# The order of a latent attention on TensorE, sums of absolutes on GpSimd and a sum of squares on VectorE in an 8-core transformer kernel

**Profile.** The page is one execution under the profiler, slowest core; times in us unless marked ns, Lnnn a source line. Parts: engine busy times, 40 slices in busy tenths (PEclk is TensorE's granted clock), DMA queues, the critical chain, the costliest instruction groups (busy, mean ns, idle before and its releaser), DMA issues.

```text
span 131.1 us, 2625 instructions; the slowest of 8 cores (129.2 to 131.1 us)
## 1 busy us (share of the span) xinstructions
PE 120.5 (92%) x888; PEld 86.3 (66%) x888; DVE 83.5 (64%) x201; ACT 77.8 (59%) x193; POOL 58.8 (45%) x97
## 2 busy tenths in 40 slices
PE   6989895799969899899999999979999999999991
PEld 2345573664636777677676667557688888888880
DVE  0948960638686474578868854357569878878521
ACT  4437998019687834755645654157398687687230
POOL 5572999991970337369887989430000000000000
PEclk9999999658999999999999999999999999999999
DMA  4799999999999999999999992000000000000001
GB/s 119 194 330 282 343 335 321 320 331 346 329 342 352 329 329 296 334 328 328 326 332 358 332 311 92 0 5 2 0 2 0 0 0 0 5 0 0 0 0 40
DMA packets 6348, 25.21 MB, mean 192 GB/s; under 512 B 704, under 2 KB 1472, under 8 KB 6080
## 3 DMA queue, kind: packets, MB, share of 16 engines
q1 hardware_dynamic: 6048, 24.89, 57.8%
q10 hardware_dynamic: 288, 0.16, 0.5%
HBM read 24.92 MB, written 0.13 MB: 191 GB/s over the span
## 4 chain that ended last, share of the span: by engine, by line
PE 70%; POOL 7%; DMA 7%; DVE 7%; ACT 3%; issue 2%; SPq 1%; DVEq 0%
PE pair_bank L1277 17%; PE pair_bank L1302 11%; DMA w_raw<-w 7%; PE pair_bank L1129 5%; PE pair_bank L1186 4%; PE pair_bank L1222 4%; PE pair_bank L1146 4%; PE pair_bank L1213 4%; POOL mout L557 3%; PE pair_bank L1291 3%; PE pair_bank L1198 3%; PE pair_bank L1169 2%; PE pair_bank L1149 2%; PE pair_bank L889 2%; POOL mout L559 2%
## 5 line engine op out<-in xcount | busy, mean ns | idle before, releaser
L1566 DVE TENSOR_TENSOR act_u<-silu,pair_bank 128x256 f32<-128x256 f32 x16 | 6.7, 421 | 9.0 <-ACT silu L857 8.1
L857 ACT ACTIVATE silu<-pair_bank,rstd 128x256 f32<-128x256 f32 (+1 forms) x17 | 7.8, 464 | 6.8 <-PE pair_bank L1277 6.7
L625 POOL TENSOR_TENSOR own_cos<-own_cos,partner_sin 128x384 f32<-128x384 f32 x7 | 7.0, 999 | 10.1 <-DVE partner_sin L1501 10.1
L789 ACT ACTIVATE probs_all<-pair_bank,lneg 128x256 f32<-128x256 f32 x16 | 7.5, 472 | 5.1 <-DVE lneg L1509 5.1
L946 PE MATMUL pair_bank<-filler 128*128 128x512 bf16 x25 | 8.7, 507 | 1.3 <-POOL filler L515 1.3
L1129 PE MATMUL pair_bank<-hT,query_raw 128*128 128x128 f32 x64 | 8.6, 278 | 0.6 <-ACT hT L779 0.6
L418 POOL TENSOR_TENSOR own_low<-own_quads,w_high 128x256 fp32r<-128x256 f32 x12 | 8.8, 758 | 0.0
L867 ACT COPY actT<-pair_bank 128x256 f32<-128x256 f32 x16 | 6.0, 375 | 4.5 <-PE pair_bank L1291 3.6
L1129 PEld LDWEIGHTS pair_bank<-hT,query_raw 128*128 128x128 f32 x64 | 7.8, 192 | 1.0 <-issue 1.0
L715 ACT ACTIVATE probs_all<-masked,negmax 128x256 f32<-128x256 f32 x16 | 6.8, 496 | 1.9 <-DVE negmax L1377 1.7
L1509 DVE TENSOR_REDUCE lneg<-pair_bank 128x2 f32<-128x512 f32 x8 | 5.5, 690 | 3.8 <-PE pair_bank L1186 3.8
(11 more groups left out here) (244 smaller groups left out, 337.2 us busy)
## 6 DMA issues: line engine op xcount, KB each, us to landing
fold_raw<-experts SPq DMA_DIRECT2D x6, 768.0 KB, 21.3
fold_raw<-fold_w SPq DMA_DIRECT2D x8, 512.0 KB, 16.0
query_raw<-query_w SPq DMA_DIRECT2D x8, 448.0 KB, 20.4
own_quads<-experts SPq DMA_DIRECT2D x4, 768.0 KB, 20.3
query_raw<-experts SPq DMA_DIRECT2D x4, 768.0 KB, 17.1
w_raw<-w SPq DMA_DIRECT2D x2, 1024.0 KB, 11.2
w_raw<-experts SPq DMA_DIRECT2D x2, 768.0 KB, 17.7
par<-params SPq DMA_DIRECT2D x1, 640.0 KB, 15.8
```

The lines of the kernel that those rows point to most:

```text
L625: nc.gpsimd.tensor_tensor(own_cos[p % 2][:], own_cos[p % 2][:], partner_sin[p % 2][:], ALU.add).then_inc(roped, 1)
L789: last = nc.scalar.activation(probs[p % 4][:, j], pair_bank[scores_pair(p)][:, j, 0:T], ACT.Exp, bias=lneg[:, h:h + 1], accum_out=lsum[:, ...
L857: nc.scalar.activation(silu[n % 2][:, 0:w], bank[n % 4][:, 0:w], ACT.Silu, scale=rstd[:]).then_inc(silu_done, 1)
```

**Old kernel.**

| what | value |
|---|---|
| device time, median of 3 runs (lowest, highest) | 134.14 us (133.8, 134.43) |
| the profiled execution's own time | 132.91 us |
| span of its slowest core (all cores 129.2 to 131.1) | 131.1 us |
| busy: TensorE, VectorE, ScalarE, GpSimd | 120.5, 83.5, 77.8, 58.8 us |
| DMA, 10 to 75 us | 0.94 to 1.04 of the 16 engines' time in each 5 us |
| TensorE's granted clock | 1.00 but for 20 to 35 us (0.88, 0.50, 0.94) |
| latent attention on TensorE, first `heads` to last `output` | 43.2 to 84.8 us |
| router and experts | 84.8 us to the end |

**Reference program.**

```python
x = x + tanh(g_xattn[0]) * L0_xattn(layernorm(x), ctx)     # 16 heads of 16, 4 KV heads, causal softmax, w_out
x = x + tanh(g_ffn[0])   * L0_ffn(layernorm(x))            # 256 -> 1024 -> 256, quantised as below
x = x + tanh(g_xattn[1]) * L1_xattn(layernorm(x), ctx)     # latent attention, 16 heads
x = x + tanh(g_ffn[1])   * L1_ffn(layernorm(x))            # router, 64 experts, top 8, and a shared expert

def _weight_quant(w):
    scale = 1.0 / clip(mean(abs(w)), EPS, None)
    return clip(round(w * scale), -1.0, 1.0) / scale

def _L1_xattn_ref(hidden_q, kv_c, Wq, w_kc_q, w_kc_kv, W_qr, W_kr, Wo):
    q_hk = (hidden_q @ Wq.T).reshape(B, S, H, K)
    q_big = rope(einsum('bshk,hkq->bshq', q_hk, w_kc_q))
    kv_r = rope(kv_c)
    q_r = einsum('bshq,hqr->bhsr', q_big, W_qr)
    k_r = einsum('bld,hdr->bhlr', kv_r, W_kr)
    attn = softmax(einsum('bhsr,bhlr->bhsl', q_r, k_r))
    ctx_lat = einsum('bhsd,hkd->bhsk', einsum('bhsl,bld->bhsd', attn, kv_r), w_kc_kv)
    return ctx_lat.reshape(B, S, H * K) @ Wo.T
```

**Modification.**

- The tables LAG and the orders per step are replaced by explicit lists of (stage, pair) for each engine. `queries` and `reduced` are each cut in two by tile form, and the two parts stand apart in the list; the order within the accumulation of `reduced` follows the list. Three folds move into the list.
- The absolutes on GpSimd: half of an absolute is now x/2 - min(x, 0) instead of max(x, 0) - x/2, the two minima of w1's part come first, and the halving and the subtraction are done once on sums. ScalarE takes its absolutes at half scale, and the matmuls over the partial sums are two instead of three.
- The first attention's last two sets: both sets of sums come before both of values; the fold between the two matmuls with w_out goes behind them; VectorE's product with the inverse moves behind the last copy of turned probabilities. The sums for w2 move from behind the turned rows `aT` to ahead of them.
- The load of Exp's table and the sum of squares before the latent attention: the first goes ahead of the copy of the turned rows, the second moves from ScalarE to VectorE.
- The four first experts' loads, which stood between those of `query_w`, go behind `shared`.

```diff
@@ -143,23 +143,38 @@
...
-LAG = {"heads": 0, "split": 1, "queries": 1, "reduced": 2, "scores": 3, "sums": 3, "scaled": 4, "turned": 5, "values": 6, "output": 7}
...
-PE_ORDER = ("heads", "turned", "scores", "queries", "folds", "output", "values", "reduced")
-ACT_ORDER = ("heads", "folds", "split", "scores", "values", "reduced")
-POOL_ORDER = ("scaled", "queries")
-DVE_ORDER = ("turned", "scores", "queries", "sums")
-PE_LAST = (("turned", 4), ("scores", 6), ("reduced", 7), ("values", 3), ("scores", 7), ("output", 2), ("turned", 5),
-           ("values", 4), ("output", 3), ("turned", 6), ("values", 5), ("output", 4), ("turned", 7), ("values", 6),
-           ("output", 5), ("values", 7), ("output", 6), ("output", 7))
-ACT_LAST = (("split", 8), ("reduced", 7), ("scores", 6), ("values", 3), ("scores", 7), ("split", 9), ("values", 4),
-            ("values", 5), ("values", 6), ("values", 7))
-POOL_LAST = (("scaled", 5), ("low", 7), ("scaled", 6), ("scaled", 7), ("low", 8), ("low", 9))
-DVE_LAST = (("turned", 4), ("scores", 6), ("scores", 7), ("sums", 6), ("turned", 5), ("sums", 7), ("turned", 6), ("turned", 7))
...
+PE_LATENT = (("heads", 0), ("heads", 1), ("spread", 0), ("queries", 0), ("queries", 1), ("rest_queries", 0),
+             ("rest_queries", 1), ("heads", 2), ("fold", 13), ("heads", 3), ("fold", 14), ("queries", 2),
+             ("rest_reduced", 0), ("queries", 3), ("reduced", 0), ("rest_queries", 2), ("rest_queries", 3), ("heads", 4),
+             ("reduced", 1), ("scores", 0), ("queries", 4), ("rest_reduced", 1), ("heads", 5), ("rest_queries", 4),
+             ("scores", 1), ("reduced", 2), ("fold", 15), ("rest_reduced", 2), ("heads", 6), ("scores", 2), ("turned", 0),
+             ("rest_reduced", 3), ("queries", 5), ("rest_queries", 5), ("reduced", 3), ("values", 0), ("scores", 3),
+             ("output", 0), ("turned", 1), ("rest_reduced", 4), ("queries", 6), ("heads", 7), ("rest_queries", 6),
+             ("reduced", 4), ("values", 1), ("reduced", 5), ("scores", 4), ("rest_reduced", 5), ("turned", 2),
+             ("queries", 7), ("rest_queries", 7), ("values", 2), ("reduced", 6), ("scores", 5), ("rest_reduced", 6),
+             ("output", 1), ("turned", 3), ("output", 2), ("rest_reduced", 7), ("reduced", 7), ("scores", 6), ("turned", 4),
+             ("scores", 7), ("values", 3), ("turned", 5), ("output", 3), ("values", 4), ("turned", 6), ("values", 5),
+             ("output", 4), ("turned", 7), ("output", 5), ("values", 6), ("values", 7), ("output", 6), ("output", 7))
+ACT_LATENT = (("heads", 0), ("heads", 1), ("split", 0), ("split", 1), ("heads", 2), ("fold", 13), ("split", 2), ("split", 3),
+              ("heads", 3), ("fold", 14), ("split", 4), ("reduced", 0), ("split", 5), ("heads", 4), ("split", 6),
+              ("split", 7), ("scores", 0), ("reduced", 1), ("heads", 5), ("split", 8), ("split", 9), ("scores", 1),
+              ("reduced", 2), ("fold", 15), ("heads", 6), ("scores", 2), ("reduced", 3), ("values", 0), ("scores", 3),
+              ("heads", 7), ("reduced", 4), ("values", 1), ("reduced", 5), ("scores", 4), ("values", 2), ("reduced", 6),
+              ("scores", 5), ("reduced", 7), ("scores", 6), ("values", 3), ("scores", 7), ("values", 4), ("values", 5),
+              ("values", 6), ("values", 7))
+POOL_LATENT = (("low", 0), ("queries", 0), ("low", 1), ("queries", 1), ("low", 2), ("low", 3), ("queries", 2), ("low", 4),
+               ("scaled", 0), ("queries", 3), ("low", 5), ("scaled", 1), ("queries", 4), ("low", 6), ("scaled", 2),
+               ("queries", 5), ("scaled", 3), ("low", 7), ("queries", 6), ("low", 8), ("low", 9), ("scaled", 4),
+               ("scaled", 5), ("scaled", 6), ("scaled", 7))
+DVE_LATENT = (("queries", 0), ("queries", 1), ("queries", 2), ("scores", 0), ("queries", 3), ("sums", 0), ("scores", 1),
+              ("queries", 4), ("sums", 1), ("scores", 2), ("turned", 0), ("queries", 5), ("sums", 2), ("scores", 3),
+              ("turned", 1), ("sums", 3), ("queries", 6), ("scores", 4), ("turned", 2), ("queries", 7), ("sums", 4),
+              ("scores", 5), ("turned", 3), ("sums", 5), ("scores", 6), ("turned", 4), ("scores", 7), ("sums", 6),
+              ("turned", 5), ("sums", 7), ("turned", 6), ("turned", 7))
...
@@ -489,11 +494,9 @@
             sp.dma_start(c_sb[:, CONSTS_EARLY:], consts[:, CONSTS_EARLY:]).then_inc(c2_in, 16)
             for p in range(HP):
                 sp.dma_start(query_raw[:, p * QRW:(p + 1) * QRW], query_w[p]).then_inc(query_in[p], 16)
-                if 1 <= p <= OWN_QUADS:
-                    sp.dma_start(quad(p - 1), experts[p - 1]).then_inc(e_in[p - 1], 16)
             sp.dma_start(sh_sb[:], shared).then_inc(sh_in, 16)
             raw = range(OWN_QUADS, OWN_QUADS + RAW_QUADS)
-            for q in range(OWN_QUADS, QUADS):
+            for q in range(QUADS):
                 if q in raw:
...
@@ -552,11 +555,13 @@
             nc.gpsimd.memset(unround[:], -ROUND).then_inc(unround_ready, 1)
             nc.gpsimd.memset(rounding[:], ROUND).then_inc(unround_ready, 1)
-            def half_absolutes(dst, raw, spare):
-                own(nc.gpsimd.tensor_scalar(dst, raw, 0.0, -NEG, ALU.max, ALU.min))
-                own(nc.gpsimd.tensor_scalar(spare, raw, 0.5, 1.0, ALU.mult, ALU.mult))
-                own(nc.gpsimd.tensor_tensor(dst, dst, spare, ALU.subtract))
+            def negative_part(dst, raw):
+                return nc.gpsimd.tensor_scalar(dst, raw, 0.0, NEG, ALU.min, ALU.max)
+            def half_absolutes(negative, entries, spare):
+                own(nc.gpsimd.tensor_scalar(spare, entries, 0.5, 1.0, ALU.mult, ALU.mult))
+                own(nc.gpsimd.tensor_tensor(negative, spare, negative, ALU.subtract))
             def fold_half(columns):
                 w = columns.shape[-1] // 2
@@ -571,11 +576,14 @@
             q = HID // 2
             g.wait_ge(w1_in, 16)
-            half_absolutes(spare_columns(4), w_raw[:, 0, 2 * q:3 * q], spare_columns(6))
-            half_absolutes(spare_columns(6), w_raw[:, 0, 3 * q:4 * q], spare_columns(2))
+            negative_part(spare_columns(4), w_raw[:, 0, 2 * q:3 * q])
+            own(negative_part(spare_columns(6), w_raw[:, 0, 3 * q:4 * q]))
             own(nc.gpsimd.tensor_tensor(spare_columns(4), spare_columns(4), spare_columns(6), ALU.add))
+            own(nc.gpsimd.tensor_tensor(spare_columns(6), w_raw[:, 0, 2 * q:3 * q], w_raw[:, 0, 3 * q:4 * q], ALU.add))
+            half_absolutes(spare_columns(4), spare_columns(6), spare_columns(6))
             fold_half(spare_columns(4)).then_inc(w_folded, 1)
             g.wait_ge(w2_in, 16)
+            own(negative_part(spare_columns(6), w_raw[:, 1, 3 * q:4 * q]))
             half_absolutes(spare_columns(6), w_raw[:, 1, 3 * q:4 * q], spare_columns(2))
             fold_half(spare_columns(6)).then_inc(w_folded, 1)
...
@@ -758,9 +762,10 @@
             act.wait_ge(unround_ready, 2)
             signs(0, 1, 0, HID).then_inc(wq_ready, 1)
             squared(xb_ready, b_var)
+            copy_folds("norm", slice(0, 1))
             signs(0, 2, HID, KD * HID).then_inc(wq_ready, 1)
             act.wait_ge(w_abs_act, 2)
-            copy_folds("norm")
+            copy_folds("norm", slice(1, None))
             copy_folds("aT")
...
@@ -772,13 +777,12 @@
                 nc.scalar.activation(hqT[:, n, D:2 * D], bank[TURNED_BANK[2 * n + 1]][:, 0:D], ACT.Copy, bias=-ROUND
                                      ).then_inc(hqT_act, 1)
             copy_folds("h1", slice(1, None))
+            warm(ACT.Exp)
+            act.wait_ge(hT_ready, 2)
+            nc.scalar.copy(hT[:, 1], bank[5][:, 0:P]).then_inc(hT_act, 1)
             act.wait_ge(kvT_ready, 1)
             nc.scalar.copy(keys_c[:], bank[1][:, 0:T]).then_inc(keys_c_sb, 1)
-            squared(xc_ready, c_var)
-            act.wait_ge(hT_ready, 2)
-            nc.scalar.copy(hT[:, 1], bank[5][:, 0:P]).then_inc(hT_act, 1)
             copy_folds("y")
-            warm(ACT.Exp)
             def exps_c(p):
...
@@ -1023,9 +1023,9 @@
                     pe.wait_ge(negmax_ready, QH)
                 else:
                     pe.wait_ge(w_scale_ready, 1)
-                for i, at in enumerate((2 * n, 2 * n + 1, 2 * n + 1)):
-                    last = nc.tensor.matmul(bank[2][:, n:n + 1], ones[:], w_abs[:, at:at + 1], start=(i == 0), stop=(i == 2))
+                for i in range(2):
+                    at = 2 * n + i
+                    last = nc.tensor.matmul(bank[2][:, n:n + 1], ones[:], w_abs[:, at:at + 1], start=(i == 0), stop=(i == 1))
                 last.then_inc(w_sum_ready, 1)
             for s in range(SETS + 1):
@@ -1040,17 +1040,16 @@
                     sums_or_values(0, 1)
                 if s == 2:
                     values(1)
-            values(2)
             weight_sum(0)
-            values(3)
+            for part in range(2):
+                for s in range(2, SETS):
+                    sums_or_values(s, part)
```

(159 more changed lines are left out.)

**Outcome.** The kernel now needs 1.1% more time.

| | kernel before | the change |
|---|---|---|
| device time, median (lowest) of 10 runs each | 134.01 us (133.26) | 135.62 us (134.34) |
| ratio to the kernel before, 95% interval | | 1.0107 (1.0076 to 1.0139) |
| the profiled execution's own time | 132.91 us | 134.51 us |
| span of its slowest core (all cores) | 131.1 us (129.2 to 131.1) | 132.7 us (130.8 to 132.7) |
| busy: TensorE, VectorE, ScalarE, GpSimd | 120.5, 83.5, 77.8, 58.8 us | 117.7, 84.0, 77.5, 54.1 us |

What follows compares the result with a forecast made beforehand. It took GpSimd's absolutes of w1 (12.35 to 22.6 us), then TensorE alone (43.2 to 84.8 us) as bounds. 134.14 - 2.6 - 2.2 = 129.3 us, or about 126.5 with a fast clamp; 128.6 between, range 125.6 to 132.0.

Steps and rivals of the forecast that it cites:

- GpSimd's absolutes: Absolutes of w1 ahead of the latent attention: 10.3 becomes 9.5 us, 0.8 less, or up to 3.4 less if the minimum-first clamp is quicker.
- slow clamp: Case on GpSimd: the clamp stays at the present 1.94 us, saving 0.8 us there; whole kernel 129.3 us.
- The clock: TensorE ahead of the latent attention: if its idle time nearly goes, the granted clock stays up, worth some 2 us more.
- The front in all: All gains in the stages ahead of the latent attention together: 2.6 us at the least, about 7 at the most.
- fast clamp: Case on GpSimd: the minimum-first clamp runs nearer 0.63 us than 1.94, saving up to 3.4 us; whole kernel about 126.5 us.
- the fold between w_out's matmuls: First attention's end on TensorE: taking this fold from between the matmuls with w_out gives 0.85 us.
- The sum: Whole kernel: 134.14 - 2.6 - 2.2 = 129.3 us at the slow end, about 126.5 at the fast; 128.6 between them.
- Fewer changes of tile form: Latent attention on TensorE: returns of full-form groups behind another form fall from 23 to 14, 9 x 0.19 = 1.7 us.
- The table load and the squares: Before the latent attention: hoisting the table and moving the squares gives at most 0.5 us.
- I take off 1 us when the front gains much: Latent attention: ScalarE's splits wait early for experts landing later in a full DMA queue, 1 us off the gain.
- strongest way to a slower end: ScalarE stands at splits of late-loaded experts, TensorE starves, clock falls, latent part grows 6 us: 135.5 us; slower 0.05.

**Why the prediction of 128.6 us was wrong.**

The change took 135.62 us, a ratio of 1.0107 to the kernel before. The main cause: ScalarE, which runs its list in order, comes to the split of an expert's weights (its cast of them to a high part) before their load has landed, and TensorE starves behind it. In the change it waits 7.4 us for the first expert quad, the weights of four experts. TensorE idles 6.0 us of that and then runs at half clock: five groups take 5.0 us, and the same five take 2.7 us (1.10 + 0.45 + 0.45 + 0.22 + 0.45) in the kernel whose splits come later. The latent attention takes 48.6 us instead of 41.6 us (42.0 us with the splits set later), more than the 5.35 us that the stages ahead of it, the front, gained.

Two parts of the change bring this on, the new order of the loads (the first four experts behind all query weights) and the earlier splits in ScalarE's list. Each is enough once the front is 5 us shorter; every kernel of the table has that shorter front:

| loads of the first experts | splits in ScalarE's list | ratio to the kernel before |
|---|---|---|
| new | new, early (the change) | 1.0107 |
| of before | new, early | 1.0138 |
| new | of before (whole latent order of before) | 1.0105 |
| of before | of before (whole latent order of before) | 0.9592 |
| of before | of before (TensorE's order new) | 0.9563 |
| new | later than in the change, the first quads' later than before too | 0.9626 |

With the new loads and the early splits it is the first quad that ScalarE waits for, likewise with the new loads alone (5.6 to 8.8 us); with the early splits alone it is the fifth (3.6 to 5.4 us). With the front of before, the new loads cost nothing (0.9999); the early splits with that front weren't tried. The queue is busy in all of these kernels, a DMA share of 1.00 to 1.01 from 40 to 75 us, and the shorter front doesn't bring the weights sooner: with the loads in the order of before, the first expert load is issued at 17.0 us in the kernel before and at 17.2 us behind the shorter front, and these loads take 19.3 to 21.4 and 20.6 to 22.0 us to land.

Point by point:

- GpSimd's absolutes, 0.8 us less with a slow clamp or 3.4 with a fast one: it was the fast one, 0.65 us instead of 1.94 for one clamp, and w1's part ended 3.1 us earlier (22.6 to 19.5, though it began 0.3 us later). Right as a branch that was left open.
- The clock, some 2 us if the idle time goes: it stays up. The granted clock from 20 to 35 us is 1.00 instead of 0.88, 0.50 and 0.94. What that alone is worth no run parts from the rest.
- The front in all, 2.6 to 7 us: inside. It is 5.35 us in the trace, and 5.5 us of device time with the rest of the change undone. But with the fast clamp the prediction's terms add up to 7.25 us, so they are 1.9 us too high. One of them counts something twice: the 0.85 us for the fold between w_out's matmuls is its length at half clock. A group of the same four matmuls takes 0.64 us at the full clock (at 41.8 us in the kernel before), and the difference is already in the term for the clock. Which of the others was too high stays open.
- The sum: with the fast clamp, 134.14 - 7.25 - 2.2 + 1 is 125.7 us and not about 126.5. With the latent order and the loads left as before, the new front alone took 128.12 us, and with TensorE's new order beside it 127.61 us. That these lie near the forecast of 128.6 us is luck as far as the sum goes: the front was 1.9 us short of the branch that came, and the new order by tile form showed no clear gain.
- Fewer changes of tile form, 9 x 0.19 = 1.7 us: the size is right for TensorE's busy time. With the splits and the loads as before and only the new order on TensorE, VectorE and the copies, it is 1.6 us less. The step from there to the time failed: TensorE idled 1.6 us more there, waiting 1.5 us for loads of query weights and 0.6 us for exponentials. The Trainium skill, page "TensorEngine Tiling (Array Packing)", section "Key Properties", says that changing the tiling mode drains TensorE. The trace fits this: the same four instructions of `queries` take 0.64 us behind another form and 0.45 us behind their own.
- The table load and the squares, at most 0.5 us: from VectorE's centred rows to ScalarE's copy of the turned rows it is 1.13 us after (36.21 to 37.34) and 1.08 before (41.61 to 42.69), so nothing there.
- "I take off 1 us when the front gains much" for splits that wait for loads: this is the step that failed. The latent attention grew by 7.0 us, 6.5 of them undone (48.6 to 42.0 us) by setting ScalarE's splits, and GpSimd's low parts that follow them, later in the lists; the kernel then took 128.55 us. The numbers for it were in the trace of before: a load takes 19.3 to 21.4 us from issue to landing, the first was issued at 17.0 us between the first loads of query_w, and the change puts it behind all eight. Issued at 27.5 us it lands at 47.7 us, while ScalarE gets there 5.5 us earlier than before, at 40.3 instead of 45.8 us. The prediction saw the mechanism, gave it 135.5 us as its strongest way to a slower end, and gave all slower ends a chance of 0.05. It was 135.62 us. That the two numbers are so close is in part luck, since the latent attention grew by 7.0 us and not by 6. The prediction tied the stall to the experts loaded behind all queries. That the earlier splits alone cost as much (135.67 us with the loads put back) it didn't say.

That ScalarE can't go past a split is what the waits show, since its third copy of heads, ready for it since 42.7 us, comes at 48.8 us, behind the split. The Trainium skill, page "TensorE: Matmul & The Clock Gate", section "Architectural detail: the array is 16× 32×32, not 1× 128×128", says that ScalarE and VectorE take their queues strictly first in, first out, and the trace agrees.

The first explanation of the loss was wrong too. It blamed the order of the loads alone, and the change with the loads put back took 135.67 us. What stays open: how much the new order by tile form would gain with the splits where they don't wait and the query weights in time; no kernel here has both without another wait in its place. A smaller loss of the new lists, 1.0 us that TensorE waits at 76.4 us for exponentials because VectorE works on the last queries ahead of the maxima, was seen in the trace of the change and not tested.

**What to carry to other kernels.**

When a change makes an early stage shorter, list every instruction behind it that waits for a transfer, with the time at which its engine will now arrive and the time at which the load lands (issue plus the measured time to landing). The full queue here didn't get faster with the kernel. Work that is needed late, such as splitting weights for a later stage, belongs in an in-order engine's list only where its load has surely landed, and an order of loads that is harmless behind a long early stage (0.9999 here) has to be tried again behind a short one (1.0105).

**What the runs showed of the hardware that was not expected.**

- GpSimd's clamp of 128x512 float32 to max(x, 0), then min with a large bound took 1.92 to 1.94 us; min(x, 0), then max with a large negative bound took 0.61 us alone and 1.29 us for two. The order of the two operations and the bounds changed together, so which of them does it isn't shown.
- A wait of 0.3 to 3.4 us of ScalarE for a load cost no time, and one of 7.4 us went with a latent attention 6.5 us longer than in the same kernel with its splits later (48.6 and 42.0 us). TensorE ran out of other work 3.0 us after ScalarE stopped (40.3 to 43.3 us), and behind its 6.0 us of idle time it ran at 1.2 GHz until about 54 us.
